# Graph attention and graph convolution on one core: source one-hots on GpSimd, zero matmuls in the adjacency loop, end tables built behind the source rows

## Chip, core and metric

One Trainium2 chip, one core of it. The metric is the device time of one execution in microseconds, the median of the runs. The kernel holds a whole stack of eight layers in one launch; nothing is shared with other cores.

## What is computed

Eight residual blocks on 512 nodes with 512 features and 8704 edges (source `src`, destination `dst`, two edge attributes, one edge weight). The change touches two of them, the third block (`L1_gnn`, three layers of graph attention) and the fifth (`L2_gnn`, a graph convolution):

```python
# L1_gnn, for each of 3 layers k; src2/dst2 have the 512 self loops appended
xl = x @ Wl[k] + bl[k]
xr = x @ Wr[k] + br[k]
m = leaky_relu(xl[src2] + xr[dst2] + ea2 @ We[k], 0.2)
logit = m @ att[k]
alpha = segment_softmax(logit, dst2, n)
out = segment_sum(xl[src2] * alpha[:, None], dst2, n) + b_out[k]
x = relu(layernorm(out + x) * gamma[k] + beta[k])
# L2_gnn
support = x @ weight
out = segment_sum(support[src] * edge_vals[:, None], dst, n) + bias
```

## The kernel before, in words

The edges are sorted on the chip into 16 classes by the block of 128 nodes in which source and destination lie. Each class is padded to tiles of 128 edges: `EB` = 84 tiles, and `EA` = 88 with the four tiles of self loops. A tile's class stands in a word in memory, six tiles to a word (`WORD`); an engine that needs it loads the word into a register (`load_word`, line 319) and cuts out an offset (`class_at`), which then addresses a part of PSUM.

Every engine has its own program, and its order is that of the code; waits between engines are counted semaphores (`Ticker`). In the class `Gat` each of three layers runs through these stages:

- `rows` (TensorE, lines 1837 to 1860): the products with Wl and Wr. ScalarE copies the first into `XL` and `XS` (lines 1991 and 1992), VectorE multiplies them with the attention vector and takes the rest for the second part of `XS` (lines 2156 and 2158 in `source_rows`), splits the linear term into `lp`, and after it makes the two parts of `XP` from the second product (lines 2170 and 2171). TensorE's `linear_terms` (line 1869) needs `lp` and, in the first layer, all eight pieces of the end tables.
- The end tables `oht` and `ohs` (one-hots of the destination and the source of every edge, by node in the block) are made once, in the first layer: SyncE broadcasts the edge ends from memory in eight pieces (line 1773), and VectorE compares each piece with the node's number (line 2111, the end of `tables`). `biases` (line 2118) comes after that.
- `edge_products` (TensorE) with `edge_logits` (VectorE): logits of all edges and their running minimum, whose steps (line 2213) depend on each other.
- `maxima` (TensorE, lines 1905 to 1925): turns the minima, clears banks with zero matmuls (line 334), and looks the minima up for every tile (line 1918, 84 matmuls of 12 columns). VectorE's `edge_weights` makes the softmax's weights meanwhile and afterwards.
- `adjacency` (TensorE, lines 1927 to 1938): for each of the 88 tiles two matmuls of 128x128x128 add (weighted one-hot of the destination) x (one-hot of the source) to a 512x512 matrix in PSUM. The weighted one-hot has two halves in 16 bits, `dh` from ScalarE (line 2020) and `dl` from VectorE (line 2265). The one-hot of the source `os` is VectorE's too (`choose`, line 2228). All three have a ring of eight buffers (`DEEP`); a writer waits on `added` until the buffer is free. TensorE loads words for tiles 3, 9, ... 39; the words of later tiles are all there by then, and those of the first tiles were loaded in `maxima`.
- `aggregate`: ScalarE reads the matrix (line 2024), TensorE turns it (line 1946) and multiplies it with `XL` (line 1952).

`graph_conv` (line 2672) has the same kind of loop once, over 84 tiles with a ring of twelve: VectorE makes the one-hots `od` and `os_` of a tile (lines 2717 and 2719), ScalarE makes the two weighted halves `dw` from `od` (line 2750), TensorE adds two matmuls (line 2796), and for the first 64 tiles one f32 matmul of the support product stands ahead of every fourth tile (line 2802). GpSimd has two memsets in `Gat` and nothing in `graph_conv`.

Of the kernel before, what the change touches and what calls it, by code (L numbers as in the profile page):

```python
# [23 lines left out]
ALU = mybir.AluOpType  # L24
# [3 lines left out]
P = 128  # L28
N = 512
D = 512  # L30
T = N // P
# [1613 lines left out]
class Gat:  # L1645
# [13 lines left out]
    def __init__(self, k, c, c_edges, edges, ahead):  # L1659
# [11 lines left out]
         self.logit, self.low, self.widened, self.rows_copied, self.pens, self.low_turned, self.low_parts, self.looked_up, self.shifted, self.exped, self.halves,  # L1671
# [3 lines left out]
             "product", "dotted", "linear_parts", "linear_out", "linear", "logit", "low", "widened", "rows_copied", "pens", "low_turned", "low_parts",  # L1675
# [121 lines left out]
    def pool(self, gp):  # L1797
        k = self.k
        gp.memset(self.eap[:, :, 15:32], 0.0)
        gp.memset(self.eap[:, :, 12:15], 1.0).then_inc(k.pool_step.sem, 1)  # L1800

# [125 lines left out]
    def adjacency(self, pe, l, words):  # L1927
        k = self.k
        for i in range(EA):
            if i % WORD == WORD // 2 and len(words) < EW:  # L1930
                words += self.words(pe, len(words), len(words) + 1)
            at, u = class_at(words, i, "place"), i % DEEP
            pe.wait_ge(self.high.sem, self.high.at(EA * l + i + 1))
            pe.wait_ge(self.chosen.sem, self.chosen.at(EA * l + i + 1))
            for half in (self.dh[l], self.dl[l]):
# [154 lines left out]
    def tables(self, v):  # L2090
# [56 lines left out]
    def source_rows(self, v, l):  # L2147
        k, ch = self.k, self.ch
        words = []
        for t in range(T):  # L2150
            if t < 3:
                self.base(v, l, t)
            else:
# [8 lines left out]
               ).then_inc(self.linear_parts.sem, 1)  # L2162
        for t in range(T):
# [63 lines left out]
    def choose(self, v, l, i):  # L2227
        v.tensor_scalar(self.os[l][i % DEEP], self.k.ramp[:, 0:P], self.k.src_f[:, i:i + 1], None, ALU.is_equal)

    def edge_weights(self, v, l):  # L2230
        k, ch, h = self.k, self.ch, EB // 2
        EARLY = 4
# [21 lines left out]
        self.choose(v, l, EARLY)  # L2254
        EARLY += 1
# [416 lines left out]
def graph_conv(k, beside):  # L2672
# [6 lines left out]
    with ExitStack() as c:  # L2679
# [13 lines left out]
        with nc.Block() as block:  # L2693
# [47 lines left out]
            def _(a):  # L2741
                a.activation(rstd[:], k.row_mv[:, :, 1], ACT.Sqrt, bias=k.eps[:, 0:1]).then_inc(k.conv_root.sem, 1)

                def weigh(i):
# [4 lines left out]
                    for q in range(2):  # L2749
                        m = a.activation(dw[u][q][:], od[u][:], ACT.Copy, scale=wf[q][:, i:i + 1])  # L2750
# [720 lines left out]
```

## Time and profile before

| | us |
|---|---|
| median of three runs | 2004.76 |
| lowest, highest | 2004.31, 2007.87 |
| the profiled execution | 2011.01 |
| its span in the trace | 2009.2 |
| busy in it: TensorE, VectorE, ScalarE, GpSimd | 1872.9, 970.7, 596.0, 106.5 |

Times in rows are microseconds from the start of the span, unless they are called ns. PE is TensorE's array, PEld its weight loads, PEldq its instruction queue, DVE VectorE, ACT ScalarE, POOL GpSimd. A row of a timeline has start, length, engine, line, operation, output and inputs, and the number of instructions merged in it; in brackets stands the idle time before and what is taken to have ended it. "issue" is a wait for nothing that the profile shows. An f32 matmul of 512 columns leaves two records.

### The profile page before, as it was taken

The numbers are of one execution on the slowest core, as the hardware profiler recorded it, in microseconds if no ns is written. First come the engines' busy times: TensorE is split into PE (matmuls) and PEld (weight loads), VectorE is DVE, ScalarE is ACT, GpSimd is POOL, SyncE is SP. The second block draws the span as 40 slices with busy tenths as digits, with TensorE's granted clock in tenths as the row PEclk, the third lists the DMA queues.
The fourth block names the chain that finished last, engine by engine and source line by source line (L and its number), as shares of the span: only waits on it lengthen the run. The fifth ranks groups of instructions, "written<-read, shape, count | busy, mean of one in ns | idle before, by whom it ended". The sixth has DMA issues, their size and how long they took to land. (4 is left out here: it accounts for less than half of the span.)

```text
span 2009.2 us, 30166 instructions
## 1 busy us (share of the span) xinstructions
PE 1872.9 (93%) x9591; PEld 1116.9 (56%) x9591; DVE 970.7 (48%) x3012; ACT 596.0 (30%) x1763; POOL 106.5 (5%) x127
## 2 busy tenths in 40 slices
PE   8999999999879989998999879979869999999999
PEld 4464557776547634763476333336435444478876
DVE  9663655000368876887788751136442233241102
ACT  1272631111237462436243622129111000110000
POOL 0000001333200000000000000000000000010001
PEclk9999999999889959995999589988899999999999
DMA  4202039986450001000002349956344223239884
GB/s 168 69 6 95 1 112 412 401 324 235 111 178 2 7 1 54 22 7 1 11 2 110 143 159 416 421 199 215 105 148 156 89 100 112 77 143 389 323 324 154
DMA packets 140635, 301.39 MB, mean 150 GB/s; under 512 B 27173, under 2 KB 36661, under 8 KB 132545
## 3 DMA queue, kind: packets, MB, share of 16 engines
q1 hardware_dynamic: 134785, 287.54, 38.8%
q0 software_dynamic: 5696, 11.82, 1.8%
q8 instruction: 93, 1.52, 0.3%
q14 instruction: 61, 0.50, 0.1%
HBM read 279.76 MB, written 19.57 MB: 149 GB/s over the span
## 5 line engine op out<-in xcount | busy, mean ns | idle before, releaser
L1331 PEld LDWEIGHTS ps<-tokT,w 128*128 128x128 f32 x2304 | 259.8, 192 | 11.4 <-issue 6.7
L1331 PE MATMUL ps<-tokT,w 128*128 128x128 f32 x2304 | 260.6, 276 | 3.8 <-DVE tokT L1481 2.3
L2197 DVE SCALAR_TENSOR_TENSOR xr<-ps,w 128x512 f32<-128x512 f32 x264 | 181.8, 689 | 33.4 <-PE ps L1900 33.0
L1900 PE MATMUL ps<-XP,wide 128*128 (+1 forms) x528 | 171.9, 407 | 0.3 <-issue 0.3
L1900 PE MATMUL ps<-XS,wide 128*128 (+1 forms) x528 | 164.9, 394 | 0.0
L2008 ACT ACTIVATE wide<-oht 128x128 fp32r<-128x128 bf16 x264 | 80.4, 309 | 164.6 <-PE ps L1900 158.8
L1900 PEld LDWEIGHTS ps<-XP,wide 128*128 128x128 f32 x528 | 94.7, 189 | 32.5 <-issue 15.2
L1900 PEld LDWEIGHTS ps<-XS,wide 128*128 128x128 f32 x528 | 99.8, 189 | 22.3
L1350 PE MATMUL ps<-w,O 128*128 128x512 f32 x256 | 111.2, 593 | 0.0
L1500 DVE TENSOR_TENSOR hT<-act,ps 128x512 f32<-128x512 f32 x20 | 13.8, 688 | 177.2 <-ACT act L1386 177.2
L2213 DVE SCALAR_TENSOR_TENSOR M<-pen,L,M 128x128 bf16 (+1 forms) x264 | 91.7, 347 | 5.9 <-DVE M L2213 4.5
L1394 ACT ACTIVATE O<-ps,b 128x128 f32<-128x128 f32 x128 | 36.5, 367 | 190.9 <-PE ps L1331 190.9
L1350 PEld LDWEIGHTS ps<-w,O 128*128 128x128 f32 x256 | 48.1, 190 | 57.3 <-issue 57.3
L334 PE MATMUL ps<-zero 128*128 128x512 bf16 x231 | 60.7, 414 | 18.8 <-PEq L2313 9.0
L1936 PE MATMUL ps<-w 128*128 128x128 f16 x352 | 63.0, 290 | 15.1 <-DVE w L2265 8.2
L2010 ACT ACTIVATE wide<-w 128x128 fp32r<-128x128 bf16 x252 | 73.9, 293 | 0.0
L1350 PE MATMUL ps<-w,hT 128*128 128x512 f32 x160 | 70.3, 593 | 0.0
L3278 DVE CAST hi<-ps 128x512 fp32r<-128x512 f32 x16 | 11.1, 692 | 121.6 <-PE ps L3199 121.6
L2020 ACT ACTIVATE w<-pen,L 128x128 f16<-128x128 bf16 x176 | 64.8, 398 | 13.6 <-PE ps L1936 9.5
L290 POOL DMA_INDIRECT edges_d<-payload,slots x68 | 65.5, 963 | 49.2 <-ACT O L1394 35.6
L3239 ACT ACTIVATE H<-ps,b 128x512 f32<-128x512 f32 x16 | 11.0, 687 | 188.6 <-PE ps L3188 188.6
L2498 PE MATMUL ps<-w,xa 128*64 128x512 f32 x256 | 58.1, 597 | 1.6 <-DVE xa L2616 1.1
(557 smaller groups left out, 2946.2 us busy)
## 6 DMA issues: line engine op xcount, KB each, us to landing
w<-L_ffn_W SPq DMA_DIRECT2D x16, 2048.0 KB, 13.1
w<-L_ffn_W SPq DMA_DIRECT2D x8, 4096.0 KB, 19.9
w<-fc1P SPq DMA_DIRECT2D x32, 1024.0 KB, 17.5
w<-fc2P SPq DMA_DIRECT2D x30, 1024.0 KB, 19.4
w<-L_ffn_w_down SPq DMA_DIRECT2D x10, 2048.0 KB, 14.3
w<-L_ffn_w_gate SPq DMA_DIRECT2D x20, 1024.0 KB, 9.7
w<-L_ffn_w_up SPq DMA_DIRECT2D x20, 1024.0 KB, 12.8
w<-L_ffn_w SPq DMA_DIRECT2D x8, 2048.0 KB, 13.8
```

The lines of the kernel that those rows point to most:

```text
L290: gp.indirect_dma_start(k.edges_d, bass.IndirectOffsetOnAxis(ap=self.slot[:, j:j + 1].bitcast(U32), axis=0), self.pay[:, j, :], None).then ...
L334: m = pe.matmul(k.ps[:, b, :], k.zero16[:, 0:P], k.zero16[:], start=True, stop=True)
L1331: m = pe.matmul(k.ps[:, 1 + (q * ins + i) % 4, s * P:(s + 1) * P], self.W1[u][i][:, f, (q * T + s) * P:(q * T + s + 1) * P], self.tokT[:, ...
L1350: m = pe.matmul(k.ps[:, 5 + u, :], self.hT[:, s, :], self.W2[u][:, s, :], start=(s == 0), stop=(s == self.HT - 1))
L1900: m = pe.matmul(bank, self.wide[:, j if i >= T else 0, i % DEEP, :], parts[:, q].rearrange("p t n -> p (t n)")[:, bass.ds(rows[j], D)], st ...
L1936: m = pe.matmul(k.ps[:, T:2 * T, :].rearrange("p b n -> p (b n)")[:, bass.ds(at, P)], half[u], self.os[l][u], start=False, stop=True, skip ...
L2008: m = a.activation(self.wide[:, 0, i % DEEP, :], self.oht[:, i * P:(i + 1) * P], ACT.Copy)
L2010: m = a.activation(self.wide[:, 1, i % DEEP, :], self.ohs[:, (i - T) * P:(i - T + 1) * P], ACT.Copy)
L2020: a.activation(self.dh[l][i % DEEP], self.pen[:, i * P:(i + 1) * P], ACT.Relu, scale=-1.0, bias=self.L[:, i:i + 1]).then_inc(self.high.sem, 1)
L2197: v.scalar_tensor_tensor(self.xr[:, i % 2, :], k.ps[:, (i + T) % DEEP, :], 0.0, self.att8, ALU.max, ALU.mult, accum_out=self.sdot[:, i:i + ...
L2213: v.scalar_tensor_tensor(low, self.pen[:, i * P:(i + 1) * P], self.L[:, i:i + 1], low, ALU.subtract, ALU.min).then_inc(self.low.sem, 1)
L2498: m = pe.matmul(k.ps[u * SL:(u + 1) * SL, q, :], XA[:, f, e * SL:(e + 1) * SL], W1[u][:, q, f, :], start=(f == 0), stop=(f == T - 1))
```

## The change

It has four parts.

1. In `Gat`, GpSimd makes `os` for all 88 tiles of each layer, behind a new semaphore `picked`. It starts when all edge products are out (layers one and two) or when the look-up is done (layer three, where the ring lies in `oht`). VectorE's `choose` is gone, and TensorE waits for `picked` as a third semaphore.
2. In `adjacency`, a matmul of zeros over 256 columns stands ahead of each tile's waits. It writes to bank 3, which is not read then.
3. The compares that make the end tables move out of `tables` into a function `ends`, called in `source_rows` of the first layer behind the split of `lp`. `biases` and the source rows now come ahead of them.
4. In `graph_conv`, GpSimd makes `os_`; VectorE makes the second weighted half `dw[u][1]` directly, in one instruction; ScalarE makes only the first.

```diff
     def pool(self, gp):
...
+        for l in range(self.LAYERS):
+            if l < self.LAYERS - 1:
+                gp.wait_ge(self.product.sem, self.product.at(EA * (l + 1)))
+            else:
+                gp.wait_ge(self.looked_up.sem, self.looked_up.at(2 * (l + 1)))
+            for i in range(EA):
+                if i >= DEEP:
+                    gp.wait_ge(self.added.sem, self.added.at(EA * l + i - DEEP + 1))
+                gp.tensor_scalar(self.os[l][i % DEEP], k.ramp[:, 0:P], k.src_f[:, i:i + 1], None, ALU.is_equal
+                                 ).then_inc(self.picked.sem, 1)
...
     def adjacency(self, pe, l, words):
...
+            pe.matmul(k.ps[:, T - 1, 0:HALF], k.zero16[:, 0:P], k.zero16[:, 0:HALF], start=True, stop=True)
             pe.wait_ge(self.high.sem, self.high.at(EA * l + i + 1))
             pe.wait_ge(self.chosen.sem, self.chosen.at(EA * l + i + 1))
+            pe.wait_ge(self.picked.sem, self.picked.at(EA * l + i + 1))
...
     def tables(self, v):
...
-        for q in range(4):
-            for j, (of, n) in enumerate(((self.oht, EA // 4), (self.ohs, EB // 4))):
-                o = slice(q * n * P, (q + 1) * n * P)
-                v.wait_ge(self.ends_back[j][q].sem, self.ends_back[j][q].at(16))
-                v.tensor_scalar(of[:, o], of[:, o], k.node_f[:, 0:1], None, ALU.is_equal).then_inc(self.owners.sem, 1)
...
     def source_rows(self, v, l):
...
         split3(v, ch, [self.lp[:, :, q] for q in range(3)], self.XL[:, :, D], self.lrest[:]
                ).then_inc(self.linear_parts.sem, 1)
+        if l == 0:
+            for q in range(T):
+                self.ends(v, q)
...
     def edge_weights(self, v, l):
...
-        EARLY = 4
...
-        if l == self.LAYERS - 1:
-            v.wait_ge(self.looked_up.sem, self.looked_up.at(2 * (l + 1)))
-        for i in range(EARLY):
-            self.choose(v, l, i)
...
-        self.choose(v, l, EARLY)
-        EARLY += 1
...
-            if i >= EARLY:
-                self.choose(v, l, i)
...
 def graph_conv(k, beside):
...
-                    v.tensor_scalar(os_[u][:], k.ramp[:, 0:P], k.src_f[:, edge], None, ALU.is_equal
-                                    ).then_inc(k.conv_ready.sem, 1)
+                    v.tensor_scalar(dw[u][1][:], k.ramp[:, 0:P], k.dst_f[:, edge], wf[1][:, i:i + 1], ALU.is_equal,
+                                    ALU.mult).then_inc(k.conv_ready.sem, 1)
...
+            @block.gpsimd
+            def _(gp):
+                for i in range(EB):
+                    u = i % AHEAD
+                    if i >= AHEAD:
+                        gp.wait_ge(k.conv_added.sem, k.conv_added.at(i - AHEAD + 1))
+                    gp.tensor_scalar(os_[u][:], k.ramp[:, 0:P], k.src_f[:, T + i:T + i + 1], None, ALU.is_equal
+                                     ).then_inc(k.conv_picked.sem, 1)
...
-                    for q in range(2):
-                        m = a.activation(dw[u][q][:], od[u][:], ACT.Copy, scale=wf[q][:, i:i + 1])
-                    m.then_inc(k.weighed.sem, 1)
+                    a.activation(dw[u][0][:], od[u][:], ACT.Copy, scale=wf[0][:, i:i + 1]).then_inc(k.weighed.sem, 1)
...
                     pe.wait_ge(k.conv_ready.sem, k.conv_ready.at(i + 1))
+                    pe.wait_ge(k.conv_picked.sem, k.conv_picked.at(i + 1))
```

TensorE's order in the adjacency of the first layer, at tile 9, before. `TENSOR_LOAD` and the two rows behind it are the word load, `REGISTER_ALU` and `ISA` cut out the offset, and `w_188` is the ring of operands:

```order
L319 TENSOR_LOAD words
L319 ISA x2
L1936 REGISTER_ALU [waits chosen_203,high_204]
L1936 REGISTER_ALU
L1936 ISA
L1936 MATMUL ps<-w_188 128x128 x2
```

The same tile now:

```order
L319 TENSOR_LOAD words
L319 ISA x2
L1943 MATMUL ps<-zero_19 128x256
L1948 REGISTER_ALU [waits src_picked_193,chosen_204,high_205]
L1948 REGISTER_ALU
L1948 ISA
L1948 MATMUL ps<-w_188 128x128 x2
```

A 256-column matmul of zeros stands ahead of the waits, and `src_picked` is a third semaphore; the rest is as it was.

VectorE's order in the first layer before, at the end of `tables` (`w_188` is `ohs` here, `dst_back` and `src_back` are the transfers' semaphores) and the start of `biases`:

```order
L2111 TENSOR_SCALAR oht<-oht,node_f 128x2816 [waits dst_back0]
L2111 TENSOR_SCALAR w_188<-w_188,node_f 128x2688 [waits src_back0]
L2111 TENSOR_SCALAR oht<-oht,node_f 128x2816 [waits dst_back1]
L2111 TENSOR_SCALAR w_188<-w_188,node_f 128x2688 [waits src_back1]
L2111 TENSOR_SCALAR oht<-oht,node_f 128x2816 [waits dst_back2]
L2111 TENSOR_SCALAR w_188<-w_188,node_f 128x2688 [waits src_back2]
L2111 TENSOR_SCALAR oht<-oht,node_f 128x2816 [waits dst_back3]
L2111 TENSOR_SCALAR w_188<-w_188,node_f 128x2688 [waits src_back3]
L2118 SCALAR_TENSOR_TENSOR xr,wc<-web,w_189 128x512 [waits gat_vectors]
```

VectorE's order now, from the last source rows (`L2171` was 2156) and the split of `lp` to the tables:

```order
L2171 SCALAR_TENSOR_TENSOR xr,XL<-XL,w_189 128x512 [waits rows_copied_196]
L2173 TENSOR_TENSOR XS_5212<-XL,XS_5212 128x512
L324 CAST lp<-XL 128x4 [waits dve_step]
L325 TENSOR_TENSOR lrest<-XL,lp 128x4 [waits dve_step]
L326 CAST lp<-lrest 128x4 [waits dve_step]
L327 TENSOR_TENSOR lrest<-lrest,lp 128x4 [waits dve_step]
L328 CAST lp<-lrest 128x4 [waits dve_step]
L2126 TENSOR_SCALAR oht<-oht,node_f 128x2816 [waits dst_back0]
L2126 TENSOR_SCALAR w_188<-w_188,node_f 128x2688 [waits src_back0]
L2126 TENSOR_SCALAR oht<-oht,node_f 128x2816 [waits dst_back1]
L2126 TENSOR_SCALAR w_188<-w_188,node_f 128x2688 [waits src_back1]
L2126 TENSOR_SCALAR oht<-oht,node_f 128x2816 [waits dst_back2]
```

The eight compares moved from ahead of `biases` to behind `lp`; the next instruction after them is the first copy of `XP` (2170 before).

## Rows read from the trace of the kernel before

**Rows 1.** From the page: granted TensorE clock in 40 slices.
```profile
PEclk9999999999889959995999589988899999999999
```

**Rows 2.** Line 1936 in the first adjacency, then the weight loads (start, length, engine, line):
```profile
L1936 PE MATMUL ps<-w x176: 218/287/315, 701.8 to 740.0; 128*128 128x128 f16 x176
...
722.43 0.13 PEld L1936 LDWEIGHTS ps<-w 128*128 128x128 f16 x2 [0.33 <-issue]
722.86 0.13 PEld L1936 LDWEIGHTS ps<-w 128*128 128x128 f16 x2 [0.29 <-issue]
723.28 0.13 PEld L1936 LDWEIGHTS ps<-w 128*128 128x128 f16 x2 [0.29 <-issue]
723.63 0.13 PEld L1936 LDWEIGHTS ps<-w 128*128 128x128 f16 x2 [0.21 <-issue]
```

**Rows 3.** Timeline around a word load in the first adjacency, all engines.
```profile
713.15 0.31 DVE L2265 TENSOR_SCALAR w<-ramp,dst_f,me 128x128 f16<-128x128 f16 x1
713.64 0.13 PEld L1936 LDWEIGHTS ps<-w 128*128 128x128 f16 x2 [0.96 <-issue]
...
714.08 0.26 DVE L2228 TENSOR_SCALAR w<-ramp,src_f 128x128 f16<-128x128 f16 x1 [0.62 <-PE ps L1936]
```

**Rows 4.** Timeline ahead of the first layer's edge products.
```profile
553.79 0.95 DVE L2111 TENSOR_SCALAR oht<-oht,node_f 128x2816 bf16<-128x2816 bf16 x1 [6.99 <-DMA oht<-dst_d]
...
561.76 0.59 ACT L1992 ACTIVATE XS<-ps 128x512 fp32r<-128x512 f32 x1
...
566.89 0.92 DVE L2111 TENSOR_SCALAR w<-w,node_f 128x2688 bf16<-128x2688 bf16 x1 [0.69 <-DMA w<-src_d]
...
578.19 0.69 DVE L2156 SCALAR_TENSOR_TENSOR xr<-XL,w 128x512 f32<-128x512 f32 x1 [0.62 <-issue]
...
580.30 0.69 DVE L2170 CAST XP<-ps 128x512 fp32r<-128x512 f32 x1
...
580.45 2.41 PE L1869 MATMUL ps<-lp,w 128*128 128x12 bf16 x84 [8.92 <-DVE lp L328]
...
591.29 0.40 PE L1888 MATMUL ps<-w 15*128 15x512 bf16 x4 [3.23 <-issue]
```

**Rows 5.** Look-up matmuls in the timeline; semaphore instructions of TensorE's queue by line.
```profile
692.82 2.25 PE L1918 MATMUL ps<-mp,oht 128*128 128x12 bf16 x84 [0.61 <-DVE mp L2239]
...
L1934 PEldq EVENT_SEMAPHORE  x264: 51/51/51, 698.8 to 1143.6; - x132
...
L1880 PEldq EVENT_SEMAPHORE  x1: 6086/6086/6086, 585.1 to 585.1; - x1
```

**Rows 6.** TensorE's timeline behind the adjacency, first layer, then second.
```profile
741.11 1.97 PE L1946 MATMUL ps<-ident,w 128*128 128x128 f32 x8 [0.78 <-ACT w L2024]
743.01 5.42 PE L1952 MATMUL ps<-XL,w 128*128 128x512 f32 x8
748.26 1.04 PE L1946 MATMUL ps<-ident,w 128*128 128x128 f32 x8
...
756.44 3.60 PE L1952 MATMUL ps<-XL,w 128*128 128x512 f32 x8
...
945.84 4.70 PE L1952 MATMUL ps<-XL,w 128*128 128x512 f32 x8
```

**Rows 7.** Busy us (instructions) of PE, PEld, DVE, ACT, POOL; clock: adjacency, convolution.
```profile
730.00:740.00 10.00, 9.20 (x49) 3.23 (x50) 7.45 (x37) 6.91 (x18) 0.00 (x0) 0.50 0.00 0
...
1370.00:1380.00 10.00, 9.49 (x54) 6.77 (x52) 7.99 (x42) 10.00 (x34) 0.00 (x0) 1.00 0.99 334
```

**Rows 8.** GpSimd's timeline at the start of the kernel.
```profile
2.51 0.29 POOL L141 TENSOR_SCALAR_AFFINE_SELECT ident<-ident 128x128 f32<-128x128 f32 x1 [0.16 <-POOL zrow L140]
2.75 0.47 POOL L144 TENSOR_SCALAR_AFFINE_SELECT before<-ones 128x128 f32<-128x128 f32 x1
```

**Rows 9.** VectorE's timeline in the third layer, behind the look-up.
```profile
1098.75 0.74 DVE L2228 TENSOR_SCALAR oht<-ramp,src_f 128x128 f16<-128x128 f16 x4 [2.35 <-PE ps L1918]
```

**Rows 10.** Line 2796, the convolution's matmuls: duration in ns min/median/max, first and last start.
```profile
L2796 PE MATMUL ps<-os,dw x168: 272/304/1096, 1357.8 to 1405.2; 128*128 128x128 f32 x168
```

More of the change, by code:

```diff
@@ L1670, in __init__ @@
          self.rows_ready, self.xr_parts, self.product, self.dotted, self.linear_parts, self.linear_out, self.linear,
-         self.logit, self.low, self.widened, self.rows_copied, self.pens, self.low_turned, self.low_parts, self.looked_up, self.shifted, self.exped, self.halves,
+         self.logit, self.picked, self.low, self.widened, self.rows_copied, self.pens, self.low_turned, self.low_parts, self.looked_up, self.shifted, self.exped, self.halves,
          self.chosen, self.high, self.added, self.tile_out, self.tile_turned, self.tile_cols, self.aggregated) = signals(
@@ L1674, in __init__ @@
              "stats", "root", "normed", "gat_turned", "gat_cols", "xl_done", "xr_done", "rows_ready", "xr_parts",
-             "product", "dotted", "linear_parts", "linear_out", "linear", "logit", "low", "widened", "rows_copied", "pens", "low_turned", "low_parts",
+             "product", "dotted", "linear_parts", "linear_out", "linear", "logit", "src_picked", "low", "widened", "rows_copied", "pens", "low_turned", "low_parts",
              "looked_up", "shifted", "gat_exped", "halves", "chosen", "high", "added", "tile_out", "tile_turned",
@@ L2106, in tables, with ends @@
             v.tensor_scalar(self.src_pick[:, :, b], self.own_f, float(b), None, ALU.is_equal)
-        for q in range(4):
-            for j, (of, n) in enumerate(((self.oht, EA // 4), (self.ohs, EB // 4))):
-                o = slice(q * n * P, (q + 1) * n * P)
-                v.wait_ge(self.ends_back[j][q].sem, self.ends_back[j][q].at(16))
-                v.tensor_scalar(of[:, o], of[:, o], k.node_f[:, 0:1], None, ALU.is_equal).then_inc(self.owners.sem, 1)
+    def ends(self, v, q):
+        k = self.k
+        for j, (of, n) in enumerate(((self.oht, EA // 4), (self.ohs, EB // 4))):
+            o = slice(q * n * P, (q + 1) * n * P)
+            v.wait_ge(self.ends_back[j][q].sem, self.ends_back[j][q].at(16))
+            v.tensor_scalar(of[:, o], of[:, o], k.node_f[:, 0:1], None, ALU.is_equal).then_inc(self.owners.sem, 1)
     def biases(self, v, l):
@@ L2225, in edge_logits @@
             lowest(i)
-    def choose(self, v, l, i):
-        v.tensor_scalar(self.os[l][i % DEEP], self.k.ramp[:, 0:P], self.k.src_f[:, i:i + 1], None, ALU.is_equal)
     def edge_weights(self, v, l):
         k, ch, h = self.k, self.ch, EB // 2
-        EARLY = 4
         v.wait_ge(self.low_turned.sem, self.low_turned.at(l + 1))
@@ L2336, in gat @@
              (g.normed, T * (L + 1)), (g.low_turned, L), (g.low_parts, L), (g.looked_up, 2 * L), (g.shifted, L),
-             (g.exped, L), (g.halves, L), (g.linear_parts, L), (g.linear_out, 2 * L), (g.linear, L), (g.logit, Q * L), (g.pens, EA),
+             (g.exped, L), (g.halves, L), (g.linear_parts, L), (g.linear_out, 2 * L), (g.linear, L), (g.picked, EA * L), (g.logit, Q * L), (g.pens, EA),
              *[(x, T * L) for x in (g.turned, g.rows_copied, g.cols, g.xl_done, g.xr_done, g.rows_ready, g.xr_parts, g.tile_out,
@@ L2680, in graph_conv @@
         (k.weights_split, k.conv_root, k.conv_normed, k.placed, k.conv_ready, k.conv_turned, k.conv_cols_v,
-         k.conv_cols_a, k.weighed, k.conv_added, k.conv_out, k.sup_out, k.at_a, k.at_v) = signals(
+         k.conv_cols_a, k.weighed, k.conv_added, k.conv_out, k.sup_out, k.at_a, k.at_v, k.conv_picked) = signals(
              c, k, "weights_split", "conv_root", "conv_normed", "placed", "conv_ready", "conv_turned",
-             "conv_cols_v", "conv_cols_a", "weighed", "conv_added", "conv_out", "sup_out", "at_a", "at_v")
+             "conv_cols_v", "conv_cols_a", "weighed", "conv_added", "conv_out", "sup_out", "at_a", "at_v", "conv_picked")
         W, bias = sb(c, k, "w", [P, T, D]), sb(c, k, "bias", [P, D])
@@ L2818, in graph_conv @@
              (k.conv_turned, T), (k.conv_cols_v, 2), (k.conv_cols_a, 2), (k.weighed, EB), (k.conv_added, EB), (k.conv_out, 2 * T), (k.sup_out, T),
-             (k.at_a, 2), (k.at_v, 2))
+             (k.at_a, 2), (k.at_v, 2), (k.conv_picked, EB))
 class ExpertChoice:
```

## The prediction

> **What bounds the kernel now.** I read the slices of the page first. TensorE is busy in nearly all of them, but its granted clock drops to about half in slices 15, 19 and 23 [rows 1]: the adjacency loops of the three graph-attention layers (the first from 701.8 to 740.3 us, 38.5 long) [rows 2]. A loop over 88 edge tiles makes two short matmuls per tile from three 128x128 operands, one by ScalarE (`dh`) and two by VectorE (`os`, the source's one-hots, and `dl`). The question is who paces it, since the change takes `os` away from VectorE.
>
> The timeline of the weight loads answers it [rows 2]: with no word load near, tiles follow at 0.43, 0.42 and 0.35 us. The order of TensorE's program has two register operations for four tiles in six and one for the other two, and the short steps are those two tiles: 4 x 0.43 + 2 x 0.35 over 6 is 0.405 us a tile. So TensorE's own queue (a semaphore, one or two register operations, an address operation, two matmuls) paces the loop, not the arithmetic. Every sixth tile up to tile 39 also loads a word of classes; its idle time is 0.96 us where 0.29 is usual, 0.67 more. [rows 3] tells who waits then: VectorE had its tile written at 713.15 + 0.31 = 713.46, stands still, and goes on at 714.08 after 0.62 us of waiting for TensorE. Its ring of eight is full. The wait "for DVE w" that the profile puts before such a matmul is the word load. The sum closes: nine tiles in 2.3 us, 36 tiles at 0.405 + 0.67/6 = 0.517 (18.6), 43 at 0.405 (17.4), together 38.3 of the 38.5 measured in the first layer. **A faster VectorE therefore gains nothing in this loop**; what matters is what the change adds to TensorE's queue, and whether GpSimd keeps up.
>
> Before the first layer's edges another chain ends last [rows 4]. VectorE stands idle 6.99 us until 553.79 for the broadcast of the edge ends and then turns eight pieces of it into one-hots, the last at 566.89, each waiting for its transfer. Only then come biases, source rows and the split of the linear term; TensorE waits 8.92 us for that at 580.45, and the edge products start at 591.29.
>
> **The change, part by part.**
> 1. Tables moved behind the rows. ScalarE's last copy of source rows ends at 561.76 + 0.59 = 562.35. From VectorE's last row product (578.19) to its first copy of the target rows (580.30) it takes 2.11 us, so that stands at 564.5 now; biases and the first rows fit into what was idle time from 546.8 on. The eight compares follow, 4 x (0.95 + 0.92) = 7.5 us, a little less as they overlap: 571.7. Their last transfer had landed by 566.89, so none waits. TensorE leaves its matmuls at 571.5 and finds what it needs. Everything from 580.30 on moves up 8.6 us at best; I take **-8.5** (bounds -9 and -6, if a table's late landing takes the place). [rows 4]
> 2. One zero matmul (128x256) per tile, 264 in all. In the queue it is one more pair of weight load and matmul. The 84 tiny pairs of the look-up run at 2.25/84 = 0.027 us [rows 5]; 264 x 0.027 = **+7.1**. In the array it takes half of a 128x512's time, runs while the queue is at its semaphores and registers, and costs nothing more.
> 3. The third wait. The existing two use one semaphore row of 51 ns; three waits ahead of the edge products also left one row [rows 5]. I take **0**; if it needs a row of its own, 264 x 0.051 = +13.5.
> 4. The clock. What follows the loop runs at the low level first: eight transposes 1.97 us against 1.04, the first products 5.42 against 3.60 (4.70 in the second layer, the third much the same) [rows 6]. The loop had two 128-column matmuls per 0.41 us and was at 0.50 [rows 7]. The convolution, in its stretch at 1.00, had those two per 0.57 us and a long f32 matmul per four tiles; with the zeros the adjacency has at least as much. So the clock holds: 1.8 + 1.1 + 1.1 for products and 0.45 a layer for the half of the transposes that doesn't wait for ScalarE, **-5.4** (0 to -8).
> 5. GpSimd makes 88 `os` a layer, eight ahead, which are ready long before they are needed. The trace has no such operation. The nearest rows are two selects over 128x128, 0.29 and 0.47 us [rows 8]; I take 0.38, below the 0.432 that a tile now takes in TensorE's queue: hidden, **0**. From below, a faster one gains nothing. From above see the rivals.
> 6. Layer three had four `os` on VectorE's path after the look-up, 0.7 us [rows 9]: **-0.7**. In the others they lay beside TensorE's look-up or its zeros.
> 7. GpSimd's first eight fall beside VectorE's row of dependent steps (minima) after the products: 0.3 us a layer if some are delayed, **+1** (0 to +3).
> 8. Convolution, 84 tiles in 47.7 us (1357.8 to 1405.5) [rows 10]. ScalarE does two operations per tile and is busy 10.00 of 10 us [rows 7]; it keeps one. VectorE swaps `os` for the second weighted one-hot. Then TensorE's queue is next: 84 x 0.405 + 13 word loads x 0.67 + 32 long records x 0.027 = 43.6 us. Its array is nearly full too, at the low level at the start, so of the 4.1 I take **-2.5** (0 to -4).
>
> Sum: -8.5 + 7.1 - 5.4 - 0.7 + 1 - 2.5 = -9.0. The profiled execution took 2011.01 us (span 2009.2, 1.8 around it), 6.25 above the median 2004.76; it should read 2002, and the median **1996**.
>
> **Two rules beside it.** [rows 3, 8] show VectorE's write at 0.31 us and GpSimd's selects at 0.29 to 0.47 but never both at once on such tiles. The Trainium skill, "SBUF — State Buffer", "Who interferes with whom", says GpSimd shares a port pair with VectorE's fast one-source operations, as an exclusive lock; that is the first rival. [rows 5] show 0.027 us for a pair. The Trainium skill, "TensorE: Matmul & The Clock Gate", "Wait — 56ns, not 53.3ns?", has about 62 ns per matmul where the sequencer decodes it in microcode; by it the zeros would cost an estimated 16.4 us in place of 7.1, and the time would be 2005.
>
> **Rivals.**
> - *GpSimd paces the loop* (slower). It decides from 0.43 us per tile. If the two engines take turns, a tile takes VectorE's 0.31 and GpSimd's 0.31 or more. Up to 0.54 only the 129 tiles without word loads pay, above it all 240 behind the first eight. At 0.50: 129 x 0.07 = +9, 2005, no change. At 0.62: 129 x 0.11 + 240 x 0.08 = +33, 2029, more with the convolution. For: durations of 0.29 to 0.47 end just at the limit. Against: consecutive GpSimd rows overlap (the second select starts 0.24 after the first) [rows 8], and VectorE has only one short write per tile left.
> - *The zeros are dear.* A register operation lengthens a tile by 0.08 us [rows 2]. If weight load and matmul each cost that, 264 x 0.16 = 42 in place of 7: 2031. Against: the 0.027 of [rows 5].
> - *The clock does not hold.* Item 4 is lost: 2001.
> - *The loop is not TensorE's.* If operands pace it after all, the loop falls from 0.43 to GpSimd's 0.36: 129 x 0.07 = 9 less, 1987, with the lower end at 1980. Against: [rows 3].
>
> **Chances.** Forecast 0.47 (its own range 1990 to 2001); GpSimd pacing at 0.45 to 0.54, 0.15 (1998 to 2009), and above that 0.15; dear zeros 0.08; clock 0.05; operands 0.10. From 1984 to 2024 leaves out most of the strong GpSimd case, part of the dear zeros and the end of the last, 0.2. About 0.2% (4 us) is what a measurement can tell from no change. Faster by more: 0.47 x 0.95 + 0.10 + half of the clock case + a third of the mild GpSimd case, 0.62; slower: 0.15 + 0.07 + 0.04, 0.26; the rest 0.12.
>
> **What would show it.** The edge products of layer one start near 582.7; the first adjacency loop lasts 38.5 + 2.4 = 40.9 us, so it ends later relative to its start, at full clock; weight loads of ordinary tiles alternate between 0.46 and 0.38; GpSimd's operation takes under 0.43 and waits for TensorE; the products behind it take 3.6. GpSimd as the last releaser of the adjacency's matmuls, with VectorE's `dl` longer than 0.31, would prove the first rival; a loop much under 38 us, the last. In the convolution ScalarE falls to half busy and the loop ends some 2.5 us sooner. I am wrong if GpSimd's operation on an f16 tile with a column scalar is not like a select.

## The result

| | before | after |
|---|---|---|
| median of four runs each, us | 2006.32 | 2022.56 |
| lowest, highest | 2004.31, 2010.96 | 2019.36, 2028.27 |
| the profiled execution (span) | 2011.01 (2009.2) | 2019.36 (2017.6) |

The ratio is 1.0082, with an interval of 1.0053 to 1.011: the change makes the kernel 0.8% **slower**, where 0.4% faster was forecast. The two profiled executions lie at opposite ends (the one before is slower than all four runs of the table, the one after is the fastest of its four), so they differ by 8.4 us of span where the medians differ by 16.

Where the 8.4 us come from is read from the first and last starts of the loops. The adjacency's matmuls (line 1936 before, 1948 now) in the three layers, and the convolution's:

```profile
L1948 PE MATMUL ps<-w x176: 219/228/314, 689.7 to 737.1; 128*128 128x128 f16 x176
...
L1948 PE MATMUL ps<-w x176: 219/228/314, 897.8 to 945.5; 128*128 128x128 f16 x176
...
L1948 PE MATMUL ps<-oht x176: 219/227/314, 1106.9 to 1154.7; 128*128 128x128 f16 x176
...
L2810 PE MATMUL ps<-os,dw x168: 272/280/1095, 1366.1 to 1414.6; 128*128 128x128 f32 x168
```

The first loop went from 38.2 us between its first and its last start [rows 2] to 47.4, the second and third from 39.2 and 40.3 to 47.7 and 47.8: **+25.2 us** in three loops. The convolution's went from 47.4 [rows 10] to 48.5, +1.1. Against that, the first layer's edge products come 9.5 us sooner after the block's start (56.6 us from its first instruction before, 47.1 now). The compares now end behind the rows, in VectorE's timeline, and nothing waits for them:

```profile
568.99 0.92 DVE L2126 TENSOR_SCALAR w<-w,node_f 128x2688 bf16<-128x2688 bf16 x1
569.82 0.68 DVE L2188 CAST XP<-ps 128x512 fp32r<-128x512 f32 x1
```
```profile
580.80 0.42 PE L1898 MATMUL ps<-w 15*128 15x512 bf16 x4 [4.97 <-DVE xr L2200]
```

The stretches from the first and second loop to the next layer's edge products are 3.2 and 1.5 us shorter, and that from the third loop to the convolution 2.3. What is left of the span (the block's start, logits and minima, what follows the convolution's loop) sums to -1.4.

GpSimd's timeline, around the first adjacency:

```profile
675.10 4.80 POOL L1809 TENSOR_SCALAR w<-ramp,src_f 128x128 f16<-128x128 f16 x8 [139.58 <-PE ps L1910]
690.08 46.47 POOL L1809 TENSOR_SCALAR w<-ramp,src_f 128x128 f16<-128x128 f16 x80 [10.18 <-PE ps L1948]
```

And its line in the grouped view (duration in ns min/median/max):

```profile
L1809 POOL TENSOR_SCALAR w<-ramp,src_f x176: 590/595/733, 675.1 to 944.4; 128x128 f16<-128x128 f16 x176
```

Eighty one-hots stand back to back without idle time: 46.47 us, 0.58 each, as long as the loop. GpSimd is the pace. The table by stretches says the same and shows the clock (busy us of PE, PEld, DVE, ACT, POOL, then the granted clock):

```profile
690.00:700.00 10.00, 7.76 (x67) 3.97 (x65) 6.88 (x22) 7.94 (x23) 9.92 (x17) 1.00 0.01 2
700.00:710.00 10.00, 8.34 (x54) 3.70 (x51) 6.79 (x18) 6.80 (x18) 10.00 (x19) 0.70 0.01 2
710.00:720.00 10.00, 8.19 (x56) 3.68 (x54) 6.65 (x18) 7.22 (x18) 10.00 (x18) 0.79 0.01 2
720.00:730.00 10.00, 9.36 (x53) 3.98 (x51) 6.37 (x18) 6.89 (x18) 10.00 (x18) 0.55 0.01 2
```

GpSimd is at 10.00 of 10; VectorE, ScalarE and TensorE all have idle time. The clock is at 1.00 first and then, as a mean of each stretch, at 0.55 to 0.79, in place of the 0.50 of [rows 7]. One view misleads here, the list of what TensorE's array waited for in this loop (us in total, times, longest):

```profile
PE ps L1948 <- issue: 3.0, 16, 0.2
PE ps L1943 <- issue: 2.1, 6, 0.4
PE ps L1948 <- ACT w L2032: 0.7, 3, 0.4
PE ps L1948 <- DVE w L2271: 0.5, 2, 0.3
```

GpSimd isn't named in it. Its pace is hidden even without the zeros: the same list of `e3_picks` below, the kernel with GpSimd's loop and no zeros, puts the waits down to "issue", ScalarE and VectorE.

```profile
PE ps L1955 <- issue: 7.1, 33, 0.3
PE ps L1955 <- ACT w L2039: 5.1, 12, 0.8
PE ps L1955 <- DVE w L2272: 1.2, 3, 0.7
```

The unbroken row of the slow engine is the better sign.

### The profile page after: what moved, and what is told of

Same layout as the page of the kernel before. It is cut to its first block and busy times, and to the rows that moved or that the text cites. A ratio compares the mean times of both kernels' runs of the same rounds, so it can differ in the third digit from the quotient of the medians.

```text
span 2017.6 us, 30694 instructions
## 1 busy us (share of the span) xinstructions
PE 1883.1 (93%) x9855; PEld 1128.4 (56%) x9855; DVE 958.7 (48%) x2748; ACT 582.3 (29%) x1679; POOL 315.2 (16%) x475
## 3 DMA queue, kind: packets, MB, share of 16 engines
q1 hardware_dynamic: 134785, 287.54, 38.6%
## 5 line engine op out<-in xcount | busy, mean ns | idle before, releaser
L1331 PEld LDWEIGHTS ps<-tokT,w 128*128 128x128 f32 x2304 | 259.8, 192 | 11.4 <-issue 6.7
L1809 POOL TENSOR_SCALAR w<-ramp,src_f 128x128 f16<-128x128 f16 x176 | 103.0, 603 | 306.4 <-PE ps L1910 286.7
L1568 POOL DMA_INDIRECT spread_d<-N,slot x12 | 11.9, 989 | 575.9 <-DVE slot L1438 572.9
L1943 PE MATMUL ps<-zero 128*128 128x256 bf16 x264 | 86.8, 334 | 6.5 <-issue 6.4
L2752 POOL TENSOR_SCALAR os<-ramp,src_f 128x128 fp32r<-128x128 f16 x84 | 54.1, 662 | 205.6 <-POOLq L2443 202.0
L1809 POOL TENSOR_SCALAR oht<-ramp,src_f 128x128 f16<-128x128 f16 x88 | 51.6, 605 | 157.6 <-PE ps L1928 155.3
L2271 DVE TENSOR_SCALAR w<-ramp,dst_f,me 128x128 f16<-128x128 f16 x176 | 60.6, 367 | 30.0 <-PE ps L1948 25.6
L2032 ACT ACTIVATE w<-pen,L 128x128 f16<-128x128 bf16 x176 | 66.7, 399 | 25.2 <-PE ps L1948 20.5
```

The costliest lines, as they stand in the source:

```text
L1331: m = pe.matmul(k.ps[:, 1 + (q * ins + i) % 4, s * P:(s + 1) * P], self.W1[u][i][:, f, (q * T + s) * P:(q * T + s + 1) * P], self.tokT[:, ...
L1809: gp.tensor_scalar(self.os[l][i % DEEP], k.ramp[:, 0:P], k.src_f[:, i:i + 1], None, ALU.is_equal).then_inc(self.picked.sem, 1)
L1943: pe.matmul(k.ps[:, T - 1, 0:HALF], k.zero16[:, 0:P], k.zero16[:, 0:HALF], start=True, stop=True)
L2032: a.activation(self.dh[l][i % DEEP], self.pen[:, i * P:(i + 1) * P], ACT.Relu, scale=-1.0, bias=self.L[:, i:i + 1]).then_inc(self.high.sem, 1)
L2271: v.tensor_scalar(self.dl[l][i % DEEP], k.ramp[:, 0:P], k.dst_f[:, i:i + 1], self.me[:, i:i + 1], ALU.is_equal, ALU.mult).then_inc(self.ch ...
```

## The experiments

Twelve kernels were run. `e1` to `e4`, `e5` to `e8` and `e9` to `e12` each shared a chip and its runs of the kernel before; a ratio times 2006 gives the microseconds that are told. `e8_widths` and `e12_by_layer` were run once each, and only their traces are read. The durations of loops and single stretches are those of one profiled execution per kernel. The column of adjacency loops has the us from the first to the last start of their matmuls, in the three layers.

**1. The four parts, one at a time.** `e1_tables` has only the move of the compares, `e2_zeros` only the matmul of zeros, `e3_picks` only GpSimd's loop in the adjacency, `e4_conv` only the convolution's part, each as in the diff of the change:

```diff
e2_zeros, in adjacency():
+            pe.matmul(k.ps[:, T - 1, 0:HALF], k.zero16[:, 0:P], k.zero16[:, 0:HALF], start=True, stop=True)
             pe.wait_ge(self.high.sem, self.high.at(EA * l + i + 1))
```

> The kernel before with one part of the change alone: the end tables are compared behind the split of the linear term. Theory (the prediction's item 1, as the trace after the change bears it out): edge products of layer one start 9.5 us sooner relative to the start of the block, and nothing else moves, so 9 us less, ratio 0.9955. Rival (the gain is swallowed by a later wait, or the piece's transfers land late): 0 to 4 us less.

> The kernel before with the 256-column matmul of zeros ahead of each adjacency tile alone; the source's one-hots stay on VectorE. Theory A (the zeros run while TensorE's queue is busy with waits and registers, and lift the clock for part of the time): the loops keep their 38.5 us, what is behind them gets 2 to 3 us shorter per layer, 3 to 7 us less in all. Theory B (the prediction's items 2 and 4): the zeros cost 2.4 us per loop in the queue and give 1.8 back behind it, +2 us. Theory C (zeros are dear in the queue): +20 us or more.

> The kernel before with the source's one-hots of the adjacency on GpSimd alone, no zeros. Theory (GpSimd paces the loop at 0.58 us per tile behind the first eight): 80 tiles in 46.5 us, each loop 8 to 9 us longer, +25 us, 2030, ratio 1.0125; the clock inside stays at the low level as TensorE does less per us. Rival (the zeros on TensorE lengthened the loop and GpSimd only followed): the loops stay within 2 us of 38.5, under +6 us.

> The kernel before with the part in the convolution alone: GpSimd makes the source's one-hots, VectorE the second weighted half. Theory (GpSimd's operation takes 0.60 to 0.65 us and replaces ScalarE's 0.57 per tile as the pace): +1 us, no difference that can be measured. Rival (the prediction's item 8): 2.5 us less.

| | ratio (interval) | us | adjacency loops |
|---|---|---|---|
| before | | | 38.2, 39.2, 40.3 |
| e1_tables | 0.9966 (0.9948 to 0.9985) | -7 | 38.3, 39.2, 40.3 |
| e2_zeros | 0.9968 (0.9952 to 0.9983) | -6 | 39.4, 39.3, 39.2 |
| e3_picks | 1.0125 (1.0095 to 1.0156) | +25 | 47.7, 47.4, 47.4 |
| e4_conv | 1.0015 (1.0000 to 1.0030) | +3 | 38.3, 39.2, 40.3 |

The four add up to +15, near the 16 of the whole. The loss is GpSimd's in the adjacency, and its rival (TensorE lengthened by the zeros, GpSimd only following) is out, since `e3_picks` has no zeros. Zeros alone cost nothing over the three loops (117.9 us against 117.7) and hold the clock, as the stretches of `e2_zeros` in the three layers show:

```profile
702.00:740.00 38.00, 32.01 (x249) 14.23 (x246) 32.61 (x158) 29.74 (x79) 0.00 (x0) 1.00 0.01 2
900.00:938.00 38.00, 31.80 (x247) 14.09 (x244) 32.33 (x157) 29.41 (x78) 0.00 (x0) 1.00 0.01 2
1100.00:1137.00 37.00, 30.96 (x238) 13.56 (x237) 31.88 (x153) 28.89 (x76) 0.00 (x0) 1.00 0.41 170
```

The weight loads of its ordinary tiles still follow at 0.43 and 0.35 us, as in [rows 2]:

```profile
714.20 0.11 PEld L1937 LDWEIGHTS ps<-w 128*128 128x128 f16 x2 [0.25 <-issue]
...
714.62 0.11 PEld L1937 LDWEIGHTS ps<-w 128*128 128x128 f16 x2 [0.25 <-issue]
...
714.98 0.11 PEld L1937 LDWEIGHTS ps<-w 128*128 128x128 f16 x2 [0.18 <-issue]
```

So neither the zeros nor the array's clock (0.50 there, 1.00 here) sets the step of a tile. That is theory A. The stretches behind its first and second loop are 5.2 and 2.6 us shorter than before; behind the third it gains nothing (0.4). `e1_tables` lands between its theory and its rival, and its interval (3 to 10 us less) reaches the theory's 9. Its first edge products begin 10.9 us sooner in the trace, but its convolution only 5.5: of the lead 1.1 us is gone by the first adjacency, 1.7 more by the third layer's edge products, and 2.1 more behind the third loop, for a reason that was not followed up. `e4_conv` is not a gain of 2.5 us; its loop takes 48.1 us.

**2. What makes GpSimd's 0.595 us.** `e8_widths` is the changed kernel with narrower writes behind the first eight tiles, so it leaves out part of the one-hots. `e12_by_layer` is the changed kernel with one edit in layer one and another in layer two, where it leaves out most of `dl`, the one weighted half that VectorE writes:

```diff
e8_widths, in pool():
-                gp.tensor_scalar(self.os[l][i % DEEP], k.ramp[:, 0:P], k.src_f[:, i:i + 1], None, ALU.is_equal
+                gp.tensor_scalar(self.os[l][i % DEEP][:, 0:(P if i < DEEP else (P // 2, 3 * P // 4, P // 4)[l])], ...
e12_by_layer, in adjacency():
+            cols = D if l == 0 else HALF
-            pe.matmul(k.ps[:, T - 1, 0:HALF], k.zero16[:, 0:P], k.zero16[:, 0:HALF], start=True, stop=True)
+            pe.matmul(k.ps[:, T - 1, 0:cols], k.zero16[:, 0:P], k.zero16[:, 0:cols], start=True, stop=True)
e12_by_layer, in edge_weights():
+            cols = 1 if l == 1 and i >= DEEP else P
-            v.tensor_scalar(self.dl[l][i % DEEP], k.ramp[:, 0:P], ...
+            v.tensor_scalar(self.dl[l][i % DEEP][:, 0:cols], k.ramp[:, 0:cols], ...
```

> The changed kernel, but behind the first eight tiles GpSimd writes only 64 of the 128 columns of a one-hot in the first layer, 96 in the second and 32 in the third, so part of the one-hots is left out. Theory A (GpSimd's price is proportional to the columns, 4.6 ns each): 0.30, 0.44 and 0.15 us; the first and third loops fall back to TensorE's pace of about 38.5 us, the second stays at about 40. Theory B (a fixed part of some 0.2 us and 3 ns per column): 0.39, 0.49, 0.30. Theory C (the price is mostly fixed, from the wait and the start of an operation): all above 0.5, and all loops stay at 46 to 47 us.

> The changed kernel with a different edit in two layers. First layer: the zeros ahead of a tile have 512 columns instead of 256. Theory (GpSimd's slower pace leaves TensorE with less work per us, so the clock falls part of the time): with the wide zeros the granted clock reads 1.00 throughout, the loop still takes 47 us, and the products behind it take 3.6 to 3.7 us. Rival: the clock still falls. Second layer: VectorE writes one column of each weighted half in place of 128 (part of the matrix is left out), so it hardly uses memory beside GpSimd. Theory (GpSimd's 0.59 us is the operation's own price): it stays at 0.57 to 0.60, the loop at 47 us. Rival (the two engines take turns at a shared port, the guess behind the prediction's first rival): it falls below 0.5 us and the loop to 40 or less.

GpSimd's groups in `e8_widths` by form (busy us, mean ns):

```profile
L1816 POOL TENSOR_SCALAR w<-ramp,src_f 128x96 f16<-128x96 f16 x80 | 40.8, 529 | 9.5 <-PE ps L1956 9.5
L1816 POOL TENSOR_SCALAR w<-ramp,src_f 128x64 f16<-128x64 f16 x80 | 34.1, 454 | 12.6 <-PE ps L1956 12.6
L1816 POOL TENSOR_SCALAR oht<-ramp,src_f 128x32 f16<-128x32 f16 x80 | 30.7, 394 | 6.9 <-PE ps L1956 5.0
```

32, 64, 96 and 128 columns take 0.394, 0.454, 0.529 and about 0.60 us on average: some 2.2 ns per column on top of a fixed 0.33. The averages hold some writes that started after a wait; the shortest of each width, 357, 436, 515 and 590 ns, give 2.4 ns per column and a fixed 0.28. Theory B has the right shape, with a larger fixed part. The loops show where the pace changes hands. With 0.454 and 0.394 they take 39.4 and 39.9 us, near TensorE's pace; with 0.529 GpSimd paces still (41.6, its 80 writes without a pause). The prediction had put that point at 0.43; between 0.454 and 0.529 is what these loops can tell.

GpSimd in the second layer of `e12_by_layer`, where VectorE writes one column per tile:

```profile
L1816 POOL TENSOR_SCALAR w<-ramp,src_f x88: 600/602/736, 888.9 to 949.0; 128x128 f16<-128x128 f16 x88
```

0.602 us, though VectorE hardly writes. It still issues an instruction per tile there (275 ns each), so this alone would not exclude that the two take turns. The end of the changed kernel's first loop does: VectorE has nothing left to do (busy 0.00, the third value of the first row), and GpSimd's last six writes take as long as all others.

```profile
733.30:736.50 3.20, 2.09 (x18) 0.94 (x18) 0.00 (x0) 0.00 (x0) 3.20 (x6) 1.00 0.00 0
```
```profile
L1809 POOL TENSOR_SCALAR w<-ramp,src_f x6: 594/594/596, 733.1 to 736.0; 128x128 f16<-128x128 f16 x6
```

The price is the operation's own, and the two engines taking turns is not what makes it. The other direction exists. VectorE's write of `dl` in the first loop has a mean of 381 ns now where it had 310 (the group's rows, of before and of after; here without the first eight):

```profile
L2265 DVE TENSOR_SCALAR w<-ramp,dst_f,me 128x128 f16<-128x128 f16 x80 | 24.8, 310 | 0.0
```
```profile
L2271 DVE TENSOR_SCALAR w<-ramp,dst_f,me 128x128 f16<-128x128 f16 x80 | 28.8, 381 | 14.4 <-PE ps L1948 12.1
```

That this is GpSimd's doing, and not the wait that now stands ahead of many of these writes, is seen in `e8_widths`: VectorE waits there too (11.4 to 11.9 us per loop), and the mean over a loop's 88 writes falls with GpSimd's width, to 341, 322 and 316 ns beside 96, 64 and 32 columns; beside 128 it is 374, 361 and 360 in the changed kernel's three layers. It costs the loop nothing, as VectorE still stands idle for 14.4 us in the first loop. The Trainium skill, "SBUF — State Buffer", "Who interferes with whom", has the port pair taken for a whole instruction where VectorE runs a fast one-source form. Whether this write is such a form no run shows. Turn-taking at every write would make each wait for the rest of GpSimd's 0.59 us as well; a median of 338 ns beside a GpSimd that never pauses shows less than that, and only on VectorE's side.

First layer of `e12_by_layer`, zeros of 512 columns:

```profile
700.00:740.00 40.00, 33.99 (x211) 12.05 (x210) 24.62 (x65) 25.79 (x65) 40.00 (x70) 1.00 0.01 2
```
```profile
743.86 3.70 PE L1973 MATMUL ps<-XL,w 128*128 128x512 f32 x8 [0.21 <-DVE w L2290]
```

The clock holds at 1.00 though GpSimd still paces (47.4 us), and the first products behind the loop take 3.70 us. In the change they take 4.44, before 5.42 [rows 6]. So what the clock lost inside the changed loop came with GpSimd's pace, at which fewer zeros run per microsecond than in `e2_zeros`; wider zeros bring it back.

**3. Without GpSimd in the adjacency.** `e5_tables_zeros` has the two parts that gain. `e6_third` is the same, with every third tile's one-hots on GpSimd:

```diff
e6_third:
+def GP(i):
+    return i % 3 == 2
e6_third, in pool():
+                if not GP(i):
+                    continue
e6_third, in choose():
+        if not GP(i):
```

> The kernel before with two parts of the change together: end tables behind the split of the linear term, and the zeros in the adjacency. The source's one-hots stay on VectorE, the convolution stays as it was. Theory (the two gains lie in different stages and add up: 7 us and 6 us alone): 13 us less, 1993, ratio 0.9935. Rival (each alone came out high or low by chance, or the second finds less to give): 6 to 9 us less.

> As the kernel with tables and zeros, but GpSimd makes every third tile's one-hots in the adjacency (tiles 2, 5, 8, ...), VectorE the others. GpSimd then needs 0.6 us in the time of three tiles, so it can't pace. Theory A (TensorE's own queue paces the loop, 0.405 us per tile and 0.67 per word load): the loops stay at 38 to 39.5 us, and the time is that of tables and zeros alone, within 2 us. Theory B (VectorE paces after all): VectorE is relieved by 0.1 us per tile, the loops get 5 to 8 us shorter each. Theory C (GpSimd's operations stretch VectorE's beside them so far that it becomes the pace): loops 2 us or more longer each.

`e5_tables_zeros`: ratio 0.9908 (0.9883 to 0.9934), 18 us less; the 13 of its parts lie at the interval's edge. Loops 38.6, 38.6 and 39.0 us. `e6_third`: 0.9925 (0.9902 to 0.9948), loops 39.2, 39.4 and 39.1. Its median is 3.7 us above that of `e5_tables_zeros`, past the 2 of theory A, but the intervals overlap. A third of VectorE's one-hots gone, and nothing gained: VectorE isn't the pace.

ScalarE is another matter. No run takes work from it in this loop, and the prediction's account of the loop has no term for it. Its writes of `dh` before the change:

```profile
717.26 2.43 ACT L2020 ACTIVATE w<-pen,L 128x128 f16<-128x128 bf16 x6 [0.71 <-PE ps L1936]
720.41 6.87 ACT L2020 ACTIVATE w<-pen,L 128x128 f16<-128x128 bf16 x17 [0.72 <-PE ps L1936]
727.47 9.83 ACT L2020 ACTIVATE w<-pen,L 128x128 f16<-128x128 bf16 x24 [0.19 <-PE ps L1936]
```

While TensorE loads words, ScalarE waits 0.7 us at each load, so it does not pace there. Behind the last load it runs almost without a pause at 9.83/24 = 0.41 us per tile, level with the queue's 0.405. In that part of the loop the two can't be told apart.

**4. TensorE's word loads.** `e9_early_words` adds to tables and zeros that seven words are loaded in `maxima`, ahead of the wait for the minima, so that none is left in the adjacency; `e10_early_third` adds the third on GpSimd to that.

```diff
e9_early_words, in maxima():
-        clear_banks(pe, k, [T] * 16)
+        clear_banks(pe, k, [T] * 6)
+        words = self.words(pe, 0, 7)
         pe.wait_ge(self.low.sem, self.low.at(EA * (l + 1)))
...
-        words = self.words(pe, 0, 2)
+        words += self.words(pe, len(words), len(words) + 2)
...
-        while len(words) < EW // 2 + 1:
+        for _ in range(EW // 2 - 1):
             clear_banks(pe, k, range(T, 2 * T))
-            words += self.words(pe, len(words), len(words) + 1)
+            if len(words) < EW:
+                words += self.words(pe, len(words), len(words) + 1)
```

> As the kernel with tables and zeros alone, but no word of classes is loaded in the adjacency loop: TensorE loads seven words while it waits for the last minima (in place of ten of the sixteen matmuls of zeros there), and the others where it loaded words between zeros before. It tests the term that carried the prediction's account of the loop, 0.67 us per word load in TensorE's queue. Theory A (the queue paces): seven loads less make each loop 4 to 4.7 us shorter, 34 to 35 us, some 12 us in all, less what the loads cost ahead of the look-up (0 to 2 us per layer); VectorE, with 0.41 us of work per tile, is then as late as the queue. Theory B (the loads only fill time that is waited anyway): the loops stay at 38 to 39 us.

> As the one with early words, and GpSimd makes every third tile's one-hots. With the loads gone VectorE (0.41 us per tile) and TensorE's queue (0.405) are level. Theory A (the queue is the pace, VectorE beside it): no difference from early words alone, within 2 us. Theory B (VectorE is the pace by now): each loop 1 to 3 us shorter. Theory C (GpSimd's operations stretch VectorE's): each loop 1 us or more longer.

The adjacency's matmuls in `e9_early_words`:

```profile
L1939 PE MATMUL ps<-w x176: 219/219/228, 691.9 to 726.6; 128*128 128x128 f16 x176
...
L1939 PE MATMUL ps<-w x176: 219/219/228, 886.8 to 921.1; 128*128 128x128 f16 x176
...
L1939 PE MATMUL ps<-oht x176: 219/219/228, 1081.3 to 1115.8; 128*128 128x128 f16 x176
```

The loops fall to 34.7, 34.3 and 34.5 us, 3.9 to 4.5 less than in `e5_tables_zeros`, where 7 x 0.67 = 4.7 was expected; the ratio to the kernel before is 0.9843 (0.9814 to 0.9873), **31 us less**. The loads were on the path, and nothing is paid for them ahead of the loop (the first starts at 691.9 us in both kernels, the others 108.2 us behind their layer's first edge product, where it was 108.1 and 108.2). `e10_early_third`: 0.9855 (0.9824 to 0.9886), loops 34.6, 34.6 and 36.0, no gain again. The 36.0 isn't GpSimd's: `e11_early_conv`, without it in the adjacency, has it too. ScalarE now runs through nearly the whole loop, here in `e10_early_third`, at 11.47/28 = 0.41 us per tile:

```profile
710.16 11.47 ACT L2042 ACTIVATE w<-pen,L 128x128 f16<-128x128 bf16 x28 [0.16 <-PE ps L1958]
```

Taking more out of TensorE's queue would therefore gain little unless ScalarE is relieved as well; no run tried it.

**5. Another division of the convolution.** `e7_conv_split` is `e5_tables_zeros`, and `e11_early_conv` is `e9_early_words`, with

```diff
in graph_conv(), per tile i:
+    def on_pool(i):
+        return i % 2 == 1
+
+    def on_dve(i):
+        return i % 4 == 1
```

GpSimd makes `os_` where `on_pool` holds, VectorE elsewhere; VectorE makes `dw[u][1]` where `on_dve` holds, ScalarE elsewhere.

> As the kernel with tables and zeros, with another division of the convolution: GpSimd makes the source's one-hots of every second tile, VectorE those of the others and the second weighted half of every fourth tile, ScalarE the rest. By the durations before: VectorE 0.49 us per tile, ScalarE 0.49, GpSimd 0.32, TensorE's queue 0.52 with its word loads. Theory (the loop in the convolution is paced by ScalarE's 0.57 and in the change by GpSimd's 0.64; freed of both it falls to the queue's 0.52): 3 to 4 us less than tables and zeros alone. Rival (the array at the low clock, or VectorE's operations stretched by GpSimd's, set the pace): 0 to 1 us less.

> The best parts together: tables behind the rows, zeros, early words, the source's one-hots of the adjacency on VectorE, and the convolution divided over three engines. Theory (gains in different stages add up): 3 us less than early words alone, about 1975 if these give 12. Rival: the early words bring nothing, and it stands at 1987.

The convolution's matmuls in `e5_tables_zeros`, in `e7_conv_split`, and in `e11_early_conv`:

```profile
L2804 PE MATMUL ps<-os,dw x168: 272/280/1095, 1341.2 to 1388.0; 128*128 128x128 f32 x168
```
```profile
L2830 PE MATMUL ps<-os,dw x168: 272/277/1068, 1339.3 to 1380.3; 128*128 128x128 f32 x168
```
```profile
L2832 PE MATMUL ps<-os,dw x168: 272/277/667, 1327.4 to 1368.5; 128*128 128x128 f32 x168
```

The loop falls from 46.8 to 41.0 us, more than expected: per tile 0.49, the time that ScalarE needs at 1.75 operations of 0.28 (it is busy for 25.00 of the 25 us from 1345 in `e7_conv_split`). Of the 5.8 us, about half or less arrives in the medians. `e7_conv_split` has 0.9895 (0.9873 to 0.9918), median 3 us under `e5_tables_zeros`; `e11_early_conv` 0.9837 (0.9807 to 0.9867), 0.7 under `e9_early_words`, within the noise. What is behind the loop in `e11_early_conv`, and then in `e9_early_words`, shows where it went in those two:

```profile
1369.66 16.74 PE L2849 MATMUL ps<-sup,at 128*128 128x512 f32 x32 [0.78 <-ACT at L2801]
1391.50 2.99 PE L588 MATMUL ps<-ident,N 128*128 128x128 f32 x16 [1.96 <-DVE N L554]
1395.69 6.98 PE L2994 MATMUL ps<-g,NT 128*128 128x16 f32 x32 [1.20 <-PEq L537]
```
```profile
1375.00 15.49 PE L2823 MATMUL ps<-sup,at 128*128 128x512 f32 x32 [0.78 <-ACT at L2778]
1395.57 2.03 PE L588 MATMUL ps<-ident,N 128*128 128x128 f32 x16 [1.96 <-DVE N L554]
1399.01 4.31 PE L2968 MATMUL ps<-g,NT 128*128 128x16 f32 x32 [1.41 <-PEq L537]
```

The same work takes 1.2, 1.0 and 2.7 us longer. The granted clock goes with it. The stretch from 1396 us of `e11_early_conv` reads 0.50 there:

```profile
1396.00:1401.00 5.00, 5.00 (x25) 5.00 (x25) 0.00 (x0) 0.93 (x1) 0.00 (x0) 0.50 1.05 389
```

In these two executions the gain of the loop is given back as the clock's low level behind it. It doesn't happen in every one. In the profiled execution of `e7_conv_split` the same work takes no longer than in that of `e5_tables_zeros` (15.45, 2.03 and 4.34 us there), and its span is 7.1 us shorter:

```profile
1381.46 15.52 PE L2847 MATMUL ps<-sup,at 128*128 128x512 f32 x32 [0.78 <-ACT at L2799]
1402.08 2.03 PE L588 MATMUL ps<-ident,N 128*128 128x128 f32 x16 [1.96 <-DVE N L554]
1405.51 4.29 PE L2992 MATMUL ps<-g,NT 128*128 128x16 f32 x32 [1.41 <-PEq L537]
```

That execution is the fastest of its six, so how often the gain arrives in full stays open.

## Why the prediction was wrong

**The step that failed is item 5**, the price of GpSimd's operation. It was taken as 0.38 us, between two selects [rows 8], and it measures 0.595. The prediction's last sentence names this as what would make it wrong. The selects have no scalar per partition and another arithmetic, and the first overlaps the second; they bound nothing on this side. With 0.58 per tile the first rival's own formula gives 129 x 0.11 + 240 x 0.04 = +24 us, hence 2020, and 2022.56 was measured. That rival had the place (GpSimd last, VectorE's `dl` longer) and the price, but the reason given there, the two engines taking turns, is not what makes it: alone, GpSimd takes 0.594 as well. That its sum comes so near is in part luck, as the other items miss by +1.5 (tables), -8 (zeros with the clock) and +5.5 (convolution) and nearly cancel. The median also lies inside the wide range, 1984 to 2024, but on the other side of no change than was forecast. Its strong form should have had much more than 0.15, since the point of decision, 0.43, lay inside the selects' own 0.29 to 0.47, and an operation with one more operand is more likely to lie above them than between.

**Item 1** (-8.5, bounds -9 to -6): -9.5 in the changed kernel's trace, a little past the bound. `XP`'s first copy started at 569.8, not 571.7. Of the 1.9 us, 0.9 is the block's earlier start in this execution, 0.5 that the source rows came sooner, and 0.4 that the eight compares took 6.8 us (563.05 to 569.82), not 7.2. Alone it is worth 7 us (3 to 10).

**Items 2 and 4** (+7.1, -5.4): the sum of the two was forecast as a loss of 1.7, and zeros alone gain 6. The zeros' 0.027 us per tile was mis-sized: the loops of `e2_zeros` show 0, with ordinary tiles at the same 0.43 and 0.35 us. The clock's part held where TensorE kept its pace (`e2_zeros`, at 1.00 in all three loops), and gave more than 5.4: 5.2 and 2.6 us behind the first two loops, though nothing clear behind the third. In the changed kernel it held only in part, because item 5 failed: the first products gained 1.0 of the 1.8 us, the transposes nothing (1.97 as before).

**Item 3** (0) agrees with the rows. The waits on three semaphores still leave one row per tile, of 51 ns (ns min/median/max), and no run isolates it:

```profile
L1946 PEldq EVENT_SEMAPHORE  x264: 51/51/496, 688.2 to 1154.3; - x132
```

**Items 6 and 7** (-0.7, +1): too small for the medians; the stretches from edge products to adjacency sum to +0.6.

**Item 8** (-2.5): wrong for the same cause as item 5, and it has no term for GpSimd at all. GpSimd's write to an fp32r tile has a median of 647 ns, and the 72 behind the first twelve take 46 us at 0.64, so they pace the loop in ScalarE's place: GpSimd is busy for 30.00 of the 30 us from 1375. With GpSimd at half the tiles the loop does get shorter, by 5.8 us.

**The account of the loop** (TensorE's queue, 0.405 us per tile and 0.67 per word load; a faster VectorE gains nothing) was right in what was tested and was the useful part. `e6_third` and `e10_early_third` take a third of the one-hots off VectorE and gain nothing, and `e9_early_words` takes seven loads out and gains 3.9 to 4.5 us per loop. What it left out is ScalarE, level with the queue at 0.41 us per tile behind the word loads.

The best of these kernels, tables behind the rows, zeros, early words, and the one-hots on VectorE, runs at 1977.65 us (2006.41 before on the same chip); with the divided convolution it is 1976.91, which can't be told from it.

## What to carry to other kernels

Work moved to an idle engine must be priced on that engine, by a row of the same operation with the same operands; where there is none, and the limit it must stay under lies inside the spread of the nearest rows, staying under it is a guess, and the sum needs the other side as well. Ask first whether the relieved engine is the pace: here it wasn't, so the move could only lose. Once a loop is known to be paced by an engine's instruction queue, what gains is taking instructions out of that queue, down to the next engine's pace, which should be looked up for all of them (here ScalarE's 0.41 us stood just behind the queue's 0.405).

## What the runs showed of the hardware

GpSimd's compare with a scalar per partition has a fixed part of about 0.3 us (0.394, 0.454, 0.529 and 0.60 us at 32, 64, 96 and 128 columns of f16), so halving the columns saves a quarter; memsets of one column take 0.1 us on the same engine. It isn't slowed by VectorE (0.594 with VectorE idle, 0.595 with it busy), but VectorE's short writes are lengthened by it, 310 to 381 ns. A matmul of zeros ahead of a wait was free in time in three loops paced by TensorE's queue (117.9 us against 117.7), and it lifted the granted clock of their later part from 0.50 to 1.00; the same zeros at a slower loop's pace did so only for part of the time.
